# ScalarE issues row 1's first-layer weights behind two transfers of 8-byte packets; VectorE and PE in a changed order

## The chip, the core and the metric

The kernel runs on one core of a Trainium2 chip. The metric is the device time of one execution in microseconds, here the median of a few runs.

## What is computed

Eight rows (b = 0 to 7) of 256 positions with 128 features pass two conditional layers with a residual each. The experts of a row come from its eight numbers in cond_8.

```python
expert = argmax(cond[b])                      # layer 0: one of 8 experts
up, gate = x @ wu.T + bu, x @ wg.T + bg       # hidden 256
x = x + (silu(up) * gate) @ wd.T + bd
w, sel = top_k(softmax(cond[b]), 2)           # layer 1: two of 8 experts, and a shared one
x = x + sum(w[k] * ((gelu(x @ G[k]) * (x @ U[k])) @ D[k])) + shared(x)   # hidden 512
```

All arithmetic is float32 in value.

## The kernel before

**Tiling.** Features lie on the 128 partitions and the 256 positions of a row on the free axis. x of all rows stays in SBUF. A row's layer 1 is six steps s = 0 to 5, numbered n = 6b + s through the kernel: two for each of the three MLPs (the shared one, k = 0, then the two experts, k = 1 and 2), and each step makes 256 of the 512 hidden values. In rows 2 and later of layer 0, and in all of layer 1, weights and moving values are split into a float32r part "hi" and a rest "lo", and each product is three matmuls (hi·hi, lo·hi, hi·lo, product3, L731, L732 and L735; a first step's are L741 to L745). Rows 0 and 1 of layer 0 take unsplit float32 matmuls straight from the loaded weights (up0_first L754, gate0_first_rows L763, down0_first L773); each chunk of 128 outputs of those is two records in the trace.

**Engines.** PE does the matmuls. ScalarE does Silu, Tanh and Gelu, and rounds weights and activations to "hi". GpSimd subtracts to get the "lo" of the weights (L329, L335, L341, L347). VectorE subtracts to get the "lo" of hidden values (rest_h, L671), multiplies gelu(gate) by up (product, L655 and L659), and does row 0's and 1's products and residuals (product0 L623, residual0 L635). Each engine's order is written out by hand, and semaphores tie them.

**Start.** SyncE loads cond twice; VectorE finds each row's experts (L553, L555) and raises routed. SyncE then waits for routed, reads row 0's expert into a register (expert_of in the code after; L269) and issues w0 of row 0 (386.5 KB, L271), the first piece of the shared weights (256 KB, L258), w0 of row 1, the second piece, the first piece of w1 of row 0 (L288), the third piece, and so on. ScalarE issues one transfer, x of rows 0 and 1, ahead of its first table load (L415). PE does warm matmuls on zeros (L874), then in this order: up and gate of row 0, down of row 0, up and gate of row 1, and layer 1 of row 0: up1 of steps 0 and 1 and then, by step, up1(s + 2), down1(s). down0_first(1) stands in step 0 between them; up0(b + 2) and down0(b + 2) stand behind steps 1 and 5.

**Waits.** silu(0) on ScalarE (L450) takes row 0's up chunk by chunk; product0(0) takes silu and gate; residual0(0) takes the down product; round_x1 (L640) and rest_x1 (L644) make the moving values of up1(0). For step n, gelu (L471), product, round_h (ScalarE, L478) and rest_h follow one another, and down1(n) waits for rest_h(n). VectorE's layer1 issues product(n + 1) ahead of rest_h(n) at every step (L687 to L691). The values of h_hi and h_lo lie in three buffers taken in turn, and those of the steps in APART in a fourth (slot, L166). For k = 2 the up1 step waits for w1_split[2][0], which GpSimd raises after L341, and that after ScalarE's L442.

Of the kernel before, what the change touches and what calls it, by code (L numbers as in the profile page):

```python
# [21 lines left out]
E, TOP_K = 8, 2  # L22
H0, H1 = 256, 512
P = 128
C0, C1 = H0 // P, H1 // P
# [19 lines left out]
STEPS = MLPS * C1 // HALF  # L45
H_RING = 3
W0_RING = 4
GATE_RING = 2
UP_RING = 3
LAG = 2  # L50
APART = (5, 11, 23, 35)
AHEAD = 2
assert STEPS % H_RING == 0 and STEPS % GATE_RING == 0 and STEPS % UP_RING == 0

# [14 lines left out]
def program(nc, x_t, cond, w0_packed, w1_packed, shared_packed, out_t):  # L69
    ctx = ExitStack()  # L70
    with ctx:
        def sb(name, shape, dt=F32):
            return ctx.enter_context(nc.sbuf_tensor(name, shape, dt))
# [4 lines left out]
        def sem(name):  # L78
            return ctx.enter_context(nc.semaphore(name))
# [6 lines left out]
        top_i = sb("top_i", [B, E], U32)  # L86
# [42 lines left out]

        h_end = tanh0  # L130

        zeros_w = sb("zeros_w", [P, P], F32R)
        zeros_m = sb("zeros_m", [P, 512], F32R)
        table_in = sb("table_in", [P, 1])
# [12 lines left out]
        def raw0(b):  # L147
            return w0_raw[b % W0_RING]
# [79 lines left out]
        down_done = sem("down_done")  # L228
        y_done = sem("y_done")
        stored = sem("stored")  # L230
        cond_loaded = sem("cond_loaded")
        route_loaded = sem("route_loaded")
        route_v_done = sem("route_v_done")
# [5 lines left out]
        def x_piece(n):  # L239

            lo, hi = X_PIECES[n]
            return x_t[lo * S * P:hi * S * P].rearrange("(p s) -> p s", p=P)

        def chunk(t, c):
            return t[:, c * S:(c + 1) * S]
# [5 lines left out]
        def _(sp):  # L251
# [9 lines left out]
                lo, hi = X_PIECES[n]  # L261
                sp.dma_start(x[:, lo * S:hi * S], x_piece(n)).then_inc(x_loaded[n], 16)

            def load0(b):

                sp.wait_ge(routed, 1)
                if b >= W0_RING:
                    sp.wait_ge(x1_done, b - W0_RING + 1)
                expert = sp.value_load(top_i[b:b + 1, 0:1], min_val=0, max_val=E - 1)  # L269
                raw, w = raw0(b), w0_packed[bass.ds(expert, 1), :, :].rearrange("e p n -> (e p) n")  # L270
                sp.dma_start(raw[:, :], w).then_inc(w0_loaded[b % W0_RING], 16)  # L271

            def load1(b, k):

                sp.wait_ge(routed, 1)
                if b >= 2:
                    sp.wait_ge(w1_split[k][1], b - 1)
                expert = sp.value_load(top_i[b:b + 1, k - 1:k], min_val=0, max_val=E - 1)
                sp.dma_start(w1_raw[k][b % 2][:, :],
                             w1_packed[bass.ds(expert, 1), :, :].rearrange("e p n -> (e p) n")  # L280
                             ).then_inc(w1_loaded[k][b % 2], 16)

            def load1_first():

                sp.wait_ge(routed, 1)
                expert = sp.value_load(top_i[0:1, 0:1], min_val=0, max_val=E - 1)
                w, cut = w1_packed[bass.ds(expert, 1), :, :].rearrange("e p n -> (e p) n"), DOWN1 // 2
                sp.dma_start(w1_raw[1][0][:, 0:cut], w[:, 0:cut]).then_inc(w1_first_loaded, 16)  # L288
                load_shared(2)
                sp.dma_start(w1_raw[1][0][:, cut:W1], w[:, cut:W1]).then_inc(w1_loaded[1][0], 16)  # L290

            def store(b):
                sp.wait_ge(y_done, b + 1)
                sp.dma_start(out_t[b, :, :], row(x, b)).then_inc(stored, 16)

            load0(0)
            load_shared(0)
            load0(1)
            load_shared(1)
            load1_first()  # L300
            load_x(1)
            load0(AHEAD)
            load1(0, 2)
# [4 lines left out]
            for b in range(B):  # L308
# [6 lines left out]
                if b + 2 + AHEAD < B:  # L315
                    load0(b + 2 + AHEAD)
            store(B - 1)
            sp.wait_ge(stored, 16 * B)


# [92 lines left out]
        @block.scalar  # L413
        def _(act):
            act.dma_start(x[:, 0:AHEAD * S], x_piece(0)).then_inc(x_loaded[0], 16)  # L415

            def round_x(b):
                for n in (1, 2):
# [129 lines left out]
        def _(dve):  # L548
# [129 lines left out]
            def layer1(b, odd, first=False, residual=True, with0=True, last=False):  # L678

                for s in range(STEPS):  # L680
                    if last and s == STEPS - 2:
                        rest_h(b * STEPS + s, s)
                        product(b * STEPS + s + 1, b, s + 1, HALF)
                    elif last and s == STEPS - 1:
                        rest_h(b * STEPS + s, s, HALF)
                    else:
                        if s < STEPS - 1:  # L687
                            product(b * STEPS + s + 1, b, s + 1)
                        else:
                            product((b + 1) * STEPS, b + 1, 0)  # L690
                        rest_h(b * STEPS + s, s)  # L691
# [24 lines left out]
            rest_x1(0)  # L716
            rest_shared(1)
            silu(1)
            product0(1)
            product(0, 0, 0)  # L720
            layer1(0, 0, first=True)
            for b in range(1, B):
                layer1(b, b % 2, residual=b < B - 1, with0=b + AHEAD < B, last=b == B - 1)
# [4 lines left out]
        def _(pe):  # L728
# [17 lines left out]
                    cols = slice(at + P, at + 2 * P)  # L746
                    product3(chunk(bank, 1), w_hi[:, cols], w_lo[:, cols], m_hi, m_lo, True, True).then_inc(ready, 1)

            def up0_first(b):

                pe.wait_ge(w0_loaded[b], 16)
                for c in range(C0):
                    cols = slice(UP0 + c * P, UP0 + (c + 1) * P)
                    last = nc.tensor.matmul(up0_at(b, c), raw0(b)[:, cols], row(x, b), start=True, stop=True)  # L754
                    if b == 0:
                        last.then_inc(up0_first_ready, 1)
                if b:
                    last.then_inc(up0_ready, 1)

            def gate0_first_rows(b):  # L760
# [116 lines left out]
            pe.wait_ge(x_loaded[0], 16)  # L877
            up0_first(0)
            gate0_first_rows(0)
            down0_first(0)  # L880
            up0_first(1)
            gate0_first_rows(1)
            up1(0, 0, 0, first=True)
            up1(1, 0, 1)
# [48 lines left out]
```

## Time and profile before

| what | value |
|---|---|
| median of 3 runs | 128.58 us (128.52 to 128.94) |
| the profiled execution | 128.72 us, of which the span is 126.8 us |
| granted TensorE clock | 1.00 of full speed in every stretch read |
| PE busy | 122.1 us (96%), 1007 matmuls |
| ScalarE, VectorE, GpSimd busy | 100.3, 90.4 and 87.2 us |
| DMA | 18.85 MB, mean 149 GB/s |

The times in the views are microseconds from the span's start. A row of the timeline gives the start, the busy time, the engine, the line and the operation, and in brackets how long the engine had been idle and what released it. A profiled matmul's start and end overlap its neighbours', so PE's pace is read from start to start. PEld is the weight load ahead of a matmul; SPq and ACTq are the queues of SyncE and ScalarE. In the views of time, the time between span and execution (1.92 us here) isn't shown.

### The profile page before, as it was taken

The numbers are of one execution on the slowest core, as the hardware profiler recorded it, in microseconds if no ns is written. First come the engines' busy times: TensorE is split into PE (matmuls) and PEld (weight loads), VectorE is DVE, ScalarE is ACT, GpSimd is POOL, SyncE is SP. The second block draws the span as 40 slices with busy tenths as digits, with TensorE's granted clock in tenths as the row PEclk, the third lists the DMA queues.
The fourth block names the chain that finished last, engine by engine and source line by source line (L and its number), as shares of the span: only waits on it lengthen the run. The fifth ranks groups of instructions, "written<-read, shape, count | busy, mean of one in ns | idle before, by whom it ended". The sixth has DMA issues, their size and how long they took to land.

```text
span 126.8 us, 2832 instructions
## 1 busy us (share of the span) xinstructions
PE 122.1 (96%) x1007; PEld 119.0 (94%) x1007; DVE 90.4 (71%) x178; ACT 100.3 (79%) x187; POOL 87.2 (69%) x76
## 2 busy tenths in 40 slices
PE   4989999999999999999999999999999999999991
PEld 4758999999999999999999999999999999999991
DVE  3545984998639975698639975699639975758591
ACT  4479899988769976998779976998769965985660
POOL 0014989999887995699586995599666971597000
DMA  2599999386396028700683029400690010001001
GB/s 90 178 267 334 421 416 379 95 289 244 90 348 230 2 46 307 312 3 0 232 298 137 0 37 336 172 0 0 180 346 17 5 45 1 0 0 41 5 0 41
DMA packets 5790, 18.85 MB, mean 149 GB/s; under 512 B 784, under 2 KB 1808, under 8 KB 5776
## 3 DMA queue, kind: packets, MB, share of 16 engines
q1 hardware_dynamic: 5632, 18.41, 41.9%
q10 hardware_dynamic: 144, 0.26, 0.7%
q8 instruction: 8, 0.13, 0.4%
q14 instruction: 6, 0.05, 0.1%
HBM read 17.62 MB, written 1.05 MB: 147 GB/s over the span
## 4 chain that ended last, share of the span: by engine, by line
PE 91%; DMA 4%; DVE 1%; ACT 1%; SPq 1%; issue 1%; ACTq 0%
PE up_ps L732 11%; PE up_ps L735 11%; PE up_ps L731 11%; PE gate_ps L731 10%; PE gate_ps L732 10%; PE gate_ps L735 10%; PE out_ps L731 9%; PE out_ps L735 9%; PE out_ps L732 9%; DMA w_raw<-w 3%; PE up_ps L754 1%; DMA route_sb<-cond 1%; PE out_ps L773 1%; PE up_ps L773 1%; PE gate_ps L763 1%; ACT silu L450 1%
## 5 line engine op out<-in xcount | busy, mean ns | idle before, releaser
L341 POOL TENSOR_TENSOR w_lo<-w_raw,w_hi 128x512 fp32r<-128x512 f32 (+1 forms) x31 | 56.5, 1849 | 10.8 <-ACT w_hi L442 10.6
L655 DVE SCALAR_TENSOR_TENSOR up_ps<-gelu_h,mix,up_ps 128x512 f32<-128x512 f32 x31 | 23.4, 754 | 23.6 <-PE up_ps L735 22.1
L471 ACT ACTIVATE gelu_h<-gate_ps 128x512 f32<-128x512 f32 (+1 forms) x49 | 28.8, 591 | 10.8 <-PE gate_ps L735 10.5
L731 PE MATMUL gate_ps<-x_hi,w_hi 128*128 128x256 f32 x107 | 29.7, 278 | 0.0
L735 PE MATMUL gate_ps<-x_lo,w_hi 128*128 128x256 f32 x107 | 29.6, 277 | 0.0
L732 PE MATMUL gate_ps<-x_hi,w_lo 128*128 128x256 f32 x107 | 29.6, 277 | 0.0
L731 PE MATMUL up_ps<-x_hi,w_hi 128*128 128x256 f32 x107 | 29.6, 277 | 0.0
L732 PE MATMUL up_ps<-x_hi,w_lo 128*128 128x256 f32 x107 | 29.6, 277 | 0.0
L735 PE MATMUL up_ps<-x_lo,w_hi 128*128 128x256 f32 x107 | 29.6, 277 | 0.0
L671 DVE TENSOR_TENSOR h_lo<-up_ps,h_hi 128x512 fp32r<-128x512 f32 x43 | 29.4, 684 | 0.1
L442 ACT CAST w_hi<-w_raw 128x512 fp32r<-128x512 f32 (+1 forms) x31 | 26.0, 844 | 2.1 <-PE out_ps L735 2.1
L478 ACT CAST h_hi<-up_ps 128x512 fp32r<-128x512 f32 x43 | 25.1, 583 | 1.0 <-DVE up_ps L659 0.6
L731 PE MATMUL out_ps<-h_hi,w_hi 128*128 128x256 f32 x88 | 24.6, 280 | 0.0
L735 PE MATMUL out_ps<-h_lo,w_hi 128*128 128x256 f32 x88 | 24.5, 278 | 0.0
L732 PE MATMUL out_ps<-h_hi,w_lo 128*128 128x256 f32 x88 | 24.3, 276 | 0.0
L731 PEld LDWEIGHTS gate_ps<-x_hi,w_hi 128*128 128x128 f32 x107 | 20.1, 188 | 0.0
L735 PEld LDWEIGHTS up_ps<-x_lo,w_hi 128*128 128x128 f32 x107 | 20.1, 188 | 0.0
L735 PEld LDWEIGHTS gate_ps<-x_lo,w_hi 128*128 128x128 f32 x107 | 20.1, 188 | 0.0
L731 PEld LDWEIGHTS up_ps<-x_hi,w_hi 128*128 128x128 f32 x107 | 20.1, 188 | 0.0
L732 PEld LDWEIGHTS gate_ps<-x_hi,w_lo 128*128 128x128 f32 x107 | 20.1, 188 | 0.0
L732 PEld LDWEIGHTS up_ps<-x_hi,w_lo 128*128 128x128 f32 x107 | 20.1, 188 | 0.0
L731 PEld LDWEIGHTS out_ps<-h_hi,w_hi 128*128 128x128 f32 x88 | 16.5, 188 | 0.3 <-DVE h_lo L671 0.2
(102 smaller groups left out, 194.0 us busy)
## 6 DMA issues: line engine op xcount, KB each, us to landing
w_raw<-w SPq DMA_DIRECT2D x15, 768.0 KB, 5.7
w_raw<-w SPq DMA_DIRECT2D x8, 386.5 KB, 5.6
out_t<-x SPq DMA_DIRECT2D x8, 128.0 KB, 4.6
w_raw<-shared SPq DMA_DIRECT2D x3, 256.0 KB, 5.1
w_raw<-w SPq DMA_DIRECT2D x1, 512.0 KB, 5.8
x<-x_t SPq DMA_DIRECT2D x1, 512.0 KB, 7.5
x<-x_t ACTq DMA_DIRECT2D x1, 256.0 KB, 2.6
w_raw<-w SPq DMA_DIRECT2D x1, 256.0 KB, 4.8
```

The source lines that it names most:

```text
L341: nc.gpsimd.tensor_tensor(w1_lo[k][:, lo:hi], w1_raw[k][odd][:, lo:hi], w1_hi[k][:, lo:hi].bitcast(F32), ALU.subtract).then_inc(w1_split[k ...
L442: nc.scalar.copy(w1_hi[k][:, lo:hi], w1_raw[k][odd][:, lo:hi]).then_inc(w1_hi_done, 1)
L450: nc.scalar.activation(chunk(silu0[b], c), up0_at(b, c), ACT.Silu, bias=bias0(b, c)).then_inc(silu0_first, 1)
L471: nc.scalar.activation(gelu_h[s % H_RING][:, cols], gate1_ps[s % GATE_RING][:, cols], ACT.Gelu_apprx_tanh).then_inc(gelu_done, 1)
L478: nc.scalar.copy(h_hi[slot(n)][:, cols], h_at(s, parts)[:, cols]).then_inc(h_hi_done, 1)
L655: ins = nc.vector.scalar_tensor_tensor(h_at(s, parts)[:, cols], gelu_h[r][:, cols], mix[:, bass.ds(b * TOP_K + k - 1, 1)], up, ALU.mult, A ...
L671: nc.vector.tensor_tensor(h_lo[r][:, cols], h_at(s, parts)[:, cols], h_hi[r][:, cols].bitcast(F32), ALU.subtract).then_inc(h_lo_done, 1)
L731: nc.tensor.matmul(out, w_hi, m_hi, start=start, stop=False)
L732: nc.tensor.matmul(out, w_lo, m_hi, start=False, stop=False)
L735: return nc.tensor.matmul(out, w_hi, m_lo, start=False, stop=stop)
L754: last = nc.tensor.matmul(up0_at(b, c), raw0(b)[:, cols], row(x, b), start=True, stop=True)
L773: last = nc.tensor.matmul(out0_at(b), raw0(b)[:, cols], chunk(h0_at(b), c), start=c == 0, stop=c == C0 - 1)
```

## The change

ScalarE now issues, behind x of rows 0 and 1, two small transfers into a new tile "touched": from w0 and from w1 the first 8 bytes of every eighth row of all eight experts' blocks, 128 packets each. It then waits for routed, reads row 1's expert into a register and issues w0 of row 1 itself. SyncE no longer issues that transfer; its later ones move up, it reads row 0's expert once for both of row 0's loads, and at the end it waits for the two small transfers too. VectorE takes product(0) ahead of product0(1), and in steps 0 and 3 of row 0 rest_h(s) ahead of product(s + 1). PE takes the first half of row 1's up product between the gate and the down product of row 0, behind a wait for the first silu. APART is (0, 3, 11, 23, 35) where it was (5, 11, 23, 35).

```diff
--- before.py
+++ after.py
@@ -48,7 +48,7 @@
 GATE_RING = 2
 UP_RING = 3
 LAG = 2
-APART = (5, 11, 23, 35)
+APART = (0, 3, 11, 23, 35)
 AHEAD = 2
 assert STEPS % H_RING == 0 and STEPS % GATE_RING == 0 and STEPS % UP_RING == 0
 
@@ -129,6 +129,7 @@
 
         h_end = tanh0
 
+        touched = sb("touched", [P, 4])
         zeros_w = sb("zeros_w", [P, P], F32R)
         zeros_m = sb("zeros_m", [P, 512], F32R)
         table_in = sb("table_in", [P, 1])
@@ -228,6 +229,7 @@
         down_done = sem("down_done")
         y_done = sem("y_done")
         stored = sem("stored")
+        touch_done = sem("touch_done")
         cond_loaded = sem("cond_loaded")
         route_loaded = sem("route_loaded")
         route_v_done = sem("route_v_done")
@@ -240,6 +242,9 @@
 
             lo, hi = X_PIECES[n]
             return x_t[lo * S * P:hi * S * P].rearrange("(p s) -> p s", p=P)
+
+        def w0_of(expert):
+            return w0_packed[bass.ds(expert, 1), :, :].rearrange("e p n -> (e p) n")
 
         def chunk(t, c):
             return t[:, c * S:(c + 1) * S]
@@ -261,29 +266,29 @@
                 lo, hi = X_PIECES[n]
                 sp.dma_start(x[:, lo * S:hi * S], x_piece(n)).then_inc(x_loaded[n], 16)
 
-            def load0(b):
+            def expert_of(b, k):
 
                 sp.wait_ge(routed, 1)
+                return sp.value_load(top_i[b:b + 1, k:k + 1], min_val=0, max_val=E - 1)
+
+            def load0(b, expert=None):
+
                 if b >= W0_RING:
                     sp.wait_ge(x1_done, b - W0_RING + 1)
-                expert = sp.value_load(top_i[b:b + 1, 0:1], min_val=0, max_val=E - 1)
-                raw, w = raw0(b), w0_packed[bass.ds(expert, 1), :, :].rearrange("e p n -> (e p) n")
-                sp.dma_start(raw[:, :], w).then_inc(w0_loaded[b % W0_RING], 16)
+                sp.dma_start(raw0(b)[:, :], w0_of(expert if b == 0 else expert_of(b, 0))
+                             ).then_inc(w0_loaded[b % W0_RING], 16)
 
             def load1(b, k):
 
-                sp.wait_ge(routed, 1)
                 if b >= 2:
                     sp.wait_ge(w1_split[k][1], b - 1)
-                expert = sp.value_load(top_i[b:b + 1, k - 1:k], min_val=0, max_val=E - 1)
+                expert = expert_of(b, k - 1)
                 sp.dma_start(w1_raw[k][b % 2][:, :],
                              w1_packed[bass.ds(expert, 1), :, :].rearrange("e p n -> (e p) n")
                              ).then_inc(w1_loaded[k][b % 2], 16)
 
-            def load1_first():
-
-                sp.wait_ge(routed, 1)
-                expert = sp.value_load(top_i[0:1, 0:1], min_val=0, max_val=E - 1)
+            def load1_first(expert):
+
                 w, cut = w1_packed[bass.ds(expert, 1), :, :].rearrange("e p n -> (e p) n"), DOWN1 // 2
                 sp.dma_start(w1_raw[1][0][:, 0:cut], w[:, 0:cut]).then_inc(w1_first_loaded, 16)
                 load_shared(2)
@@ -293,11 +298,11 @@
                 sp.wait_ge(y_done, b + 1)
                 sp.dma_start(out_t[b, :, :], row(x, b)).then_inc(stored, 16)
 
-            load0(0)
+            first = expert_of(0, 0)
+            load0(0, first)
             load_shared(0)
-            load0(1)
             load_shared(1)
-            load1_first()
+            load1_first(first)
             load_x(1)
             load0(AHEAD)
             load1(0, 2)
@@ -315,6 +320,7 @@
                 if b + 2 + AHEAD < B:
                     load0(b + 2 + AHEAD)
             store(B - 1)
+            sp.wait_ge(touch_done, 32)
             sp.wait_ge(stored, 16 * B)
 
 
@@ -413,6 +419,12 @@
         @block.scalar
         def _(act):
             act.dma_start(x[:, 0:AHEAD * S], x_piece(0)).then_inc(x_loaded[0], 16)
+            for n, packed in enumerate((w0_packed, w1_packed)):
+                act.dma_start(touched[:, 2 * n:2 * n + 2], packed.rearrange("e (r p) n -> (e r) p n", r=P // E)[:, 0, 0:2]
+                              ).then_inc(touch_done, 16)
+            act.wait_ge(routed, 1)
+            second = act.value_load(top_i[1:2, 0:1], min_val=0, max_val=E - 1)
+            act.dma_start(raw0(1)[:, :], w0_of(second)).then_inc(w0_loaded[1], 16)
 
             def round_x(b):
                 for n in (1, 2):
@@ -683,6 +695,9 @@
                         product(b * STEPS + s + 1, b, s + 1, HALF)
                     elif last and s == STEPS - 1:
                         rest_h(b * STEPS + s, s, HALF)
+                    elif first and s in (0, SILU_AT):
+                        rest_h(b * STEPS + s, s)
+                        product(b * STEPS + s + 1, b, s + 1)
                     else:
                         if s < STEPS - 1:
                             product(b * STEPS + s + 1, b, s + 1)
@@ -716,8 +731,8 @@
             rest_x1(0)
             rest_shared(1)
             silu(1)
+            product(0, 0, 0)
             product0(1)
-            product(0, 0, 0)
             layer1(0, 0, first=True)
             for b in range(1, B):
                 layer1(b, b % 2, residual=b < B - 1, with0=b + AHEAD < B, last=b == B - 1)
@@ -746,15 +761,15 @@
                     cols = slice(at + P, at + 2 * P)
                     product3(chunk(bank, 1), w_hi[:, cols], w_lo[:, cols], m_hi, m_lo, True, True).then_inc(ready, 1)
 
-            def up0_first(b):
+            def up0_first(b, chunks=range(C0)):
 
                 pe.wait_ge(w0_loaded[b], 16)
-                for c in range(C0):
+                for c in chunks:
                     cols = slice(UP0 + c * P, UP0 + (c + 1) * P)
                     last = nc.tensor.matmul(up0_at(b, c), raw0(b)[:, cols], row(x, b), start=True, stop=True)
                     if b == 0:
                         last.then_inc(up0_first_ready, 1)
-                if b:
+                if b and chunks[-1] == C0 - 1:
                     last.then_inc(up0_ready, 1)
 
             def gate0_first_rows(b):
@@ -877,8 +892,10 @@
             pe.wait_ge(x_loaded[0], 16)
             up0_first(0)
             gate0_first_rows(0)
+            pe.wait_ge(silu0_first, 1)
+            up0_first(1, range(1))
             down0_first(0)
-            up0_first(1)
+            up0_first(1, range(1, C0))
             gate0_first_rows(1)
             up1(0, 0, 0, first=True)
             up1(1, 0, 1)
```

## Rows read from the trace of the kernel before

**Rows 1.** the page's head: length of the profiled span

```profile
span 126.8 us, 2832 instructions
```

**Rows 2.** the chain that ended last, 0 to 12 us: start, duration, what

```profile
3.50 3.21 DMA w_raw<-w
...
6.85 0.69 PE up_ps L754 x2
...
7.62 0.85 ACT silu L450 x2
...
8.50 0.50 DVE h_first L623
...
9.04 1.13 PE out_ps L773 x4
10.17 0.90 PE up_ps L754 x4
```

**Rows 3.** busy time of each engine in stretches; clock, DMA share, GB/s last

```profile
3.10:4.40 1.30, 1.30 (x5) 1.02 (x4) 0.34 (x5) 0.00 (x0) 0.00 (x0) 1.00 0.04 10
4.40:5.40 1.00, 1.00 (x4) 0.81 (x3) 0.64 (x7) 0.39 (x2) 0.00 (x0) 1.00 0.85 213
5.40:6.90 1.50, 1.22 (x4) 0.55 (x3) 1.26 (x8) 1.35 (x2) 0.00 (x0) 1.00 1.09 322
12.00:20.00 8.00, 8.00 (x67) 7.89 (x66) 5.79 (x12) 7.43 (x16) 7.40 (x7) 1.00 1.02 414
30.00:50.00 20.00, 20.00 (x179) 20.00 (x178) 14.74 (x27) 16.07 (x32) 16.79 (x17) 1.00 0.50 164
33.60:34.60 1.00, 1.00 (x11) 1.00 (x10) 0.41 (x1) 1.00 (x3) 0.92 (x2) 1.00 0.95 197
```

**Rows 4.** SyncE's timeline: start, duration, issue

```profile
5.08 0.34 SPq L271 DMA_DIRECT2D w_raw<-w  x1
```

**Rows 5.** PE's weight loads, 8 to 12 us

```profile
9.04 0.73 PEld L773 LDWEIGHTS out_ps<-h_first,w_raw 128*128 128x128 f32 x4 [0.63 <-DVE h_first L623]
9.93 0.73 PEld L754 LDWEIGHTS up_ps<-x,w_raw 128*128 128x128 f32 x4 [0.17 <-DMA w_raw<-w]
...
11.55 0.19 PEld L741 LDWEIGHTS gate_ps<-x_hi,w_hi 128*128 128x128 f32 x1
```

**Rows 6.** ScalarE's timeline to 26 us

```profile
0.72 0.38 ACTq L415 DMA_DIRECT2D x<-x_t  x1
1.13 1.28 ACT L530 ACT_TABLE_LOAD   x1 [1.13 <-PEq L926]
4.99 0.26 ACT L530 ACTIVATE top_e<-top_d 128x64 f32<-128x64 f32 x1 [2.58 <-DVE top_d L569]
...
7.62 0.47 ACT L450 ACTIVATE silu<-up_ps,w_raw 128x256 f32<-128x256 f32 x1 [0.86 <-PE up_ps L754]
...
17.51 1.59 ACT L442 CAST w_hi<-w_raw 128x1024 fp32r<-128x1024 f32 x2
```

**Rows 7.** VectorE's timeline to 26 us

```profile
11.05 0.43 DVE L644 TENSOR_TENSOR x_lo<-x,x_hi 128x256 fp32r<-128x256 f32 x1
...
15.87 0.69 DVE L671 TENSOR_TENSOR h_lo<-up_ps,h_hi 128x512 fp32r<-128x512 f32 x1
...
23.42 0.75 DVE L655 SCALAR_TENSOR_TENSOR up_ps<-gelu_h,mix,up_ps 128x512 f32<-128x512 f32 x1
24.07 0.69 DVE L671 TENSOR_TENSOR h_lo<-up_ps,h_hi 128x512 fp32r<-128x512 f32 x1
```

**Rows 8.** GpSimd's timeline to 26 us

```profile
12.75 1.29 POOL L347 TENSOR_TENSOR w_lo<-w_raw,w_hi 128x512 fp32r<-128x512 f32 x1
...
18.65 5.10 POOL L341 TENSOR_TENSOR w_lo<-w_raw,w_hi 128x1024 fp32r<-128x1024 f32 x3 [0.43 <-ACT w_hi L442]
```

**Rows 9.** PE's timeline, one wait in row 0's step 3

```profile
24.52 0.28 PE L735 MATMUL up_ps<-x_lo,w_hi 128*128 128x256 f32 x1
24.81 0.39 PE L731 MATMUL out_ps<-h_hi,w_hi 128*128 128x256 f32 x1
```

## The prediction

> **What bounds the kernel now.** I read the coarse stretches first, to see which engine is full and from when; then the chain that ended last, for what stands ahead of that; then each engine's own timeline, for who is nearly late. From 12 us on, PE is busy in the whole of every stretch shown, while VectorE, ScalarE and GpSimd are not all full [rows 3]. So the time is PE's work plus what delays its beginning, plus a few waits inside row 0. The beginning is a chain without slack: w0 of row 0 is issued at 3.50 and takes 3.21 to land, PE starts at 6.85, silu at 7.62, product0 at 8.50, and row 0's down product at 9.04 [rows 2]. Call PE's start s = 6.85. Two openings show. PE's weight loads stand idle for 0.63 ahead of the down product and for 0.17 more for w0 of row 1 [rows 5], which SyncE issues only at 5.08 [rows 4].
>
> **The order on PE.** Four records of row 1's up product take 0.90 in the chain [rows 2], so its first half is 0.45. The change puts it into the opening of 0.63 [rows 5]: 0.45 off, and the down product still starts at about s + 2.19, provided that w0 of row 1 has landed by then. With that weight in place the 0.17 ahead of it goes too; part of it lies under running matmuls, so I take 0.12, with 0 and 0.17 as ends. What is late next? PE now reaches layer 1 of row 0 (weight load at 11.55 [rows 5]) about 0.57 sooner, at 10.98. Its first moving value is ready when VectorE starts the rest of x1 at 11.05 [rows 7]; but the real pace there is set by matmuls in flight, whose last one in the chain ends later than the load of the next starts, so I cost this at 0.0, with 0.1 as its upper end. Up1 of step 2 needs GpSimd's L347, which starts at 12.75 and takes 1.29 [rows 8], to 14.04. PE comes to it two steps of twelve matmuls behind the first: 67 records in 8.00 us are 0.119 each, less as some are missing, so 24 times 0.117, or 2.8. Row 1's up records end at 11.07 in the chain [rows 2], its four gate records 0.9 later, so the first step starts near 11.8 before and 11.2 now, and step 2 at 14.0: a new wait of 0.05, between 0 and 0.15.
>
> **The order on VectorE.** In row 0's step 0 rest_h(0) came at 15.87, behind product0(1), product(0) and product(1) [rows 7]. Done at 16.56, it would be about 0.2 late for a PE that arrives 0.6 sooner. The new order takes it ahead of product(1), whose like lasts 0.75, and product(0) ahead of the pair of product0(1) lets ScalarE round sooner. So this edit earns nothing by itself; it keeps 0.2 from being given back. In step 3 there is a wait to be won: PE's matmul at 24.52 is followed by the next at 24.81 [rows 9], 0.29 where 0.12 is the pace, hence 0.17 lost. It waits for rest_h(3), 24.07 with 0.69, which stood behind product(4), 23.42 with 0.75 [rows 7]. Exchanged, rest_h(3) ends some 0.65 sooner, at 24.1, and PE would arrive at 24.64 less 0.57, or 24.07. So 0.15 off, ends 0 and 0.17. product(4), now later by 0.69, is wanted by down1(4) two steps on; more than a step of PE (1.4 us) hides it. APART changes only which buffer holds two steps' hidden values: 0, with 0.1 either way, as no row shows buffers of differing speed.
>
> **GpSimd and ScalarE behind it.** GpSimd starts L341 for k = 2 at 18.65 after waiting 0.43 for ScalarE's L442 at 17.51 [rows 6, 8]. PE wants that piece 0.6 sooner too. ScalarE had waited for product(0) and product(1); with product(0) first, its roundings move up by about 0.4 and L341 with them. So at worst 0.2 of the gain is lost there, and 0 at best; I take 0.05. Sum of all orders: -0.45 -0.12 +0.05 -0.15 +0.05 = -0.62; with the ends, -0.8 to -0.1.
>
> **What ScalarE's transfers cost ScalarE.** One issue is 0.38 [rows 6]. The two small ones run from 1.10 to about 1.9, ahead of routed; the expert's register is read as on SyncE, so w0 of row 1 goes out near 3.5 and ends its issue near 3.9. The table load (1.13, lasting 1.28 [rows 6]) stands behind all this, 3.9 to 5.2. ScalarE had been idle for 2.58 up to 4.99 [rows 6], so this exponential is late by about 0.25; silu had 0.86 of idle ahead of it [rows 6], which takes it. Nothing on the path, up to 0.6 of further delay. SyncE's later issues move up by one transfer and two register reads; nobody on PE's path waits for them here.
>
> **What decides: when w0 of row 0 lands.** In 4.40 to 5.40 the DMA engines are busy for 0.85 but move only 213 GB/s, then 322, and later, with work queued, 414 [rows 3]. w0 of row 0 is 396 kB; so it is over on average at 5.4 + 183/322 = 5.97 and lands at 6.71 [rows 2]. Queued data that came at once would take 396/414 = 0.96, to 5.36: 0.6 sooner. The small packets read from every expert's block ahead of time, when the DMA engines are idle (share 0.04 at 3.10 to 4.40 [rows 3]). If what makes the first microsecond slow is the first access to a place, they remove it. But now w0 of row 1 goes out at the same moment. Both, 792 kB, shared evenly, end at 4.4 + 792/414 = 6.31 if the slow start is gone (+0.35 against 5.97), and at 5.4 + (792 - 213)/322 = 7.2 if it isn't (+1.2). In the first case, part of the 0.74 between average end and landing is the spread of single engines held up at their beginning, and should shrink by some 0.3. So s moves by 0 in the first case and by +1.2 in the second, and by -0.6 if w0 of row 0 is served first at full rate.
>
> Here the Trainium skill speaks against the change. "DMA: Bandwidth & Descriptors", section "Issuing engines are not separate DMA queues", says that transfers from different engines run on the same 16 DMA engines and interleave, and that a second issuer saves only issue time. By that rule the loss is the second rival's below, 129.1 where nothing is warmed.
>
> **Forecast.** s unchanged, orders -0.62, and a little for the shorter stall of later transfers, not counted: span 126.8 - 0.62 = 126.18 [rows 1]; with the 1.92 around it 128.1; the median stands 0.14 under the profiled execution (128.58 against 128.72), so 127.96, say 127.9.
>
> **Rivals.**
> First, w0 of row 0 is served first and quick: s at -0.6, and 127.3. For it: SyncE has no small transfers ahead on its queue. Against: both wait for one signal and should issue within 0.1.
> Second, slower: the two loads share the engines and the small packets warm nothing. Place: landing of w0 of row 0; price +1.2; net +0.58, and 129.1. It decides once s is later by more than 0.62. For it: at 33.60 a transfer starts at only 197 GB/s [rows 3]; by SyncE's order it is row 3's first w1, and the seeded inputs give rows 1 and 3 the same expert 4, so its block had been read. A slow start isn't bound to a first reading alone; it may belong to a queue that starts from empty. Against: there other transfers of whole blocks lie between the two readings, here only cond.
> Third, the small packets do half of it: s at +0.6, and the orders' gain is just given back, 128.6.
> Fourth, the change doesn't do what it says: w0 of row 1 lands after s + 1.72. PE then stands before row 0's down product, which it never did, and each microsecond counts in full. Its landing took until about 9.9 from 5.08 [rows 4, 5], 4.8; from 3.50 that gives 8.3, just in time. It needs no case of its own: where it is later, it falls under the second.
>
> **Chances.** Forecast with orders at work and s near 6.85: 0.50. Quick: 0.10. Half: 0.20. Slower: 0.20. About 0.3% (0.39 us) is what a measurement of this kernel can tell from no change; so the first two are faster, 0.60, the half case is the same, 0.20, and the rest slower, 0.20. The range goes from the quick case, 127.2, to the slower one, 129.1.
>
> **What would show it.** In the changed profile: ScalarE's issue of w0 near 3.5; PE's first L754 at 6.85 give or take 0.2, and if it comes at 7.3 or later, the sharing has won; over 300 GB/s in 4.40 to 5.40 if the small packets work, about 210 if not; a pair of L754 records ahead of L773 with hardly any idle time between; the wait behind 24.52 gone. The forecast is wrong if row 0's down product comes later than 9.3, or if GpSimd's L341 makes PE wait for more than 0.2 at k = 2.

## The result, and the profile after

| | before | after |
|---|---|---|
| median | 128.61 us | 130.31 us (129.47, 129.72, 130.91 and 131.05) |
| ratio, with 95% interval | | 1.012 [1.008, 1.017] |
| the profiled execution, and its span | 128.72 us, 126.8 us | 129.47 us, 127.6 us |

The change made the kernel slower. The four executions fall in two pairs: the two near 129.6 had a granted TensorE clock of 1.00, the two near 131.0 one of 0.987. The profiled one is of the first pair, so its span shows 0.8 us of the loss and not the rest. (The ratios of all comparisons here leave disturbed executions out; the medians don't.)

The chain that ended last, after the change, at its beginning (start, duration, what; it answers to [rows 2]):

```profile
3.49 4.54 DMA w_raw<-w
8.04 0.14 issue
8.17 0.67 PE up_ps L769 x2
8.84 0.43 PE gate_ps L769 x2
9.27 0.43 PE gate_ps L778 x2
9.71 0.43 PE up_ps L778 x2
10.14 0.43 PE up_ps L769 x2
10.57 0.94 PE out_ps L788 x4
```

Row 0's w0 lands 4.54 after its issue, where it took 3.21, and PE starts at 8.17 where it started at 6.85: 1.32 later. Behind it, half of row 1's up product (10.14) now stands ahead of the down product (10.57 in the chain, which counts from the end of the matmul before), as the change has it, with no idle piece between. Silu and product0 have left the chain.

Busy time by stretch, PE first, granted clock, DMA share and GB/s last (it answers to [rows 3]):

```profile
3.10:4.40 1.30, 1.30 (x5) 1.02 (x4) 0.32 (x5) 0.56 (x1) 0.00 (x0) 1.00 0.13 11
4.40:5.40 1.00, 1.00 (x4) 0.81 (x3) 0.55 (x6) 0.98 (x2) 0.00 (x0) 1.00 0.88 155
5.40:6.90 1.50, 1.28 (x3) 0.46 (x2) 1.27 (x7) 1.48 (x2) 0.00 (x0) 1.00 0.92 336
6.90:8.10 1.20, 0.00 (x0) 0.00 (x0) 0.23 (x2) 0.01 (x1) 0.00 (x0) 1.00 1.03 398
12.00:20.00 8.00, 8.00 (x63) 7.72 (x62) 6.99 (x15) 7.72 (x16) 6.51 (x7) 1.00 1.03 415
```

The first microsecond of loads moves 155 GB/s where it moved 213, the next stretch 336 against 322, and from 6.9 on 398: the DMA engines are full, and PE does nothing at all from 6.9 to 8.1. It isn't an idle queue that row 0's w0 waits for, but its own turn among full ones.

The queue of ScalarE and what follows on it, then SyncE's (they answer to [rows 6] and [rows 4]):

```profile
1.16 0.93 ACTq L423 DMA_DIRECT2D touched<-w  x2
3.44 0.37 ACTq L427 DMA_DIRECT2D w_raw<-w  x1
3.84 1.28 ACT L542 ACT_TABLE_LOAD   x1 [3.84 <-issue]
5.14 0.26 ACT L542 ACTIVATE top_e<-top_d 128x64 f32<-128x64 f32 x1
...
8.95 0.47 ACT L462 ACTIVATE silu<-up_ps,w_raw 128x256 f32<-128x256 f32 x1 [2.04 <-PE up_ps L769]
```

```profile
3.49 0.34 SPq L278 DMA_DIRECT2D w_raw<-w  x1
3.88 0.91 SPq L263 DMA_DIRECT2D w_raw<-shared  x2
4.97 0.34 SPq L293 DMA_DIRECT2D w_raw<-w  x1
```

Row 1's w0 is issued at 3.44, 0.05 ahead of row 0's. ScalarE's table load moved to 3.84, its exponential to 5.14, 0.15 later than before, and silu had 2.04 of idle ahead of it: none of that is in the path.

PE's weight loads (they answer to [rows 5]), and PE in row 0's step 3 (it answers to [rows 9]):

```profile
8.14 0.30 PEld L769 LDWEIGHTS up_ps<-x,w_raw 128*128 128x128 f32 x2 [2.19 <-issue]
...
9.76 0.41 PEld L769 LDWEIGHTS up_ps<-x,w_raw 128*128 128x128 f32 x2
10.36 0.73 PEld L788 LDWEIGHTS out_ps<-h_first,w_raw 128*128 128x128 f32 x4 [0.19 <-DVE h_first L635]
...
12.41 0.19 PEld L756 LDWEIGHTS gate_ps<-x_hi,w_hi 128*128 128x128 f32 x1
```

```profile
25.31 0.28 PE L750 MATMUL up_ps<-x_lo,w_hi 128*128 128x256 f32 x1
25.43 0.28 PE L746 MATMUL out_ps<-h_hi_apart,w_hi 128*128 128x256 f32 x1
```

From PE's start to layer 1 it is 12.41 - 8.17 = 4.24, where it was 11.55 - 6.85 = 4.70: 0.46 gained. In step 3 the matmuls now start 0.12 apart, where 0.29 stood: the 0.17 is gone. The first matmul behind that wait had also taken longer, and up to the gate product behind it the gain is 0.28. So PE is 0.51 late there (26.13 against 25.62), and 0.34 late at 30.91 against 30.57; what makes up this last 0.17 isn't traced. One wait is new, ahead of up0(3) (start to start 0.33 where 0.12 is the pace), and GpSimd ends what it waits for at 33.84 + 1.31 = 35.15:

```profile
34.87 0.28 PE L750 MATMUL out_ps<-h_lo,w_hi 128*128 128x256 f32 x1
35.20 0.39 PE L746 MATMUL up_ps<-x_hi,w_hi 128*128 128x256 f32 x1
```

```profile
33.84 1.31 POOL L335 TENSOR_TENSOR w_lo<-w_raw,w_hi 128x512 fp32r<-128x512 f32 x1
```

In the kernel before, the same step (there L329) ended at 34.34 and PE came to it at 34.65, 0.3 later:

```profile
33.02 1.32 POOL L329 TENSOR_TENSOR w_lo<-w_raw,w_hi 128x512 fp32r<-128x512 f32 x1
```

In the changed kernel the chain that ended last now stands on GpSimd, one piece behind the other with only 0.75 of issue time between, from the first of these two lines to the second:

```profile
13.49 0.62 POOL sigmoid L374
...
33.89 1.27 POOL w_lo L335
```

So GpSimd sets how much of PE's gain in row 0 counts. The wait costs 0.35 in all: PE is 0.33 late ahead of it (34.30 against 33.97) and 0.68 late at the gate product behind it (36.01 against 35.33), and it stays so up to the last matmul (124.58 against 123.90). In sum PE starts 1.32 later and ends 0.68 later; the span is 0.8 longer.

### The profile page after: what moved, and what is told of

Read it like the earlier page. It is cut to its first block, busy times and chain, and to the rows that moved or that the text cites. A ratio compares the mean times of both kernels' runs of the same rounds, so it can differ in the third digit from the quotient of the medians.

```text
span 127.6 us, 2835 instructions
## 1 busy us (share of the span) xinstructions
PE 121.7 (95%) x1007; PEld 118.8 (93%) x1007; DVE 90.3 (71%) x178; ACT 100.3 (79%) x187; POOL 87.1 (68%) x76
## 4 chain that ended last, share of the span: by engine, by line
PE 73%; POOL 16%; DMA 5%; DVE 2%; issue 1%; SPq 1%
POOL w_lo L347 9%; PE up_ps L746 9%; PE up_ps L747 9%; PE up_ps L750 9%; PE gate_ps L747 8%; PE gate_ps L750 8%; PE gate_ps L746 8%; PE out_ps L750 7%; PE out_ps L747 7%; PE out_ps L746 7%; DMA w_raw<-w 4%; POOL w_lo L335 3%; POOL w_lo L353 2%; DMA route_sb<-cond 1%; POOL w_lo L341 1%
## 5 line engine op out<-in xcount | busy, mean ns | idle before, releaser
L347 POOL TENSOR_TENSOR w_lo<-w_raw,w_hi 128x512 fp32r<-128x512 f32 (+1 forms) x31 | 56.5, 1846 | 10.7 <-ACT w_hi L454 10.4
L683 DVE TENSOR_TENSOR h_lo<-up_ps,h_hi 128x512 fp32r<-128x512 f32 x42 | 28.7, 684 | 0.1
L490 ACT CAST h_hi<-up_ps 128x512 fp32r<-128x512 f32 x42 | 24.5, 583 | 0.5 <-DVE up_ps L667 0.4
L750 PE MATMUL out_ps<-h_lo,w_hi 128*128 128x256 f32 x86 | 23.9, 278 | 0.0
L747 PE MATMUL out_ps<-h_hi,w_lo 128*128 128x256 f32 x86 | 23.7, 276 | 0.0
L746 PE MATMUL out_ps<-h_hi,w_hi 128*128 128x256 f32 x86 | 23.7, 276 | 0.0
L750 PEld LDWEIGHTS out_ps<-h_lo,w_hi 128*128 128x128 f32 x86 | 16.1, 188 | 0.1
```

The source lines that it names most:

```text
L347: nc.gpsimd.tensor_tensor(w1_lo[k][:, lo:hi], w1_raw[k][odd][:, lo:hi], w1_hi[k][:, lo:hi].bitcast(F32), ALU.subtract).then_inc(w1_split[k ...
L490: nc.scalar.copy(h_hi[slot(n)][:, cols], h_at(s, parts)[:, cols]).then_inc(h_hi_done, 1)
L683: nc.vector.tensor_tensor(h_lo[r][:, cols], h_at(s, parts)[:, cols], h_hi[r][:, cols].bitcast(F32), ALU.subtract).then_inc(h_lo_done, 1)
L746: nc.tensor.matmul(out, w_hi, m_hi, start=start, stop=False)
L747: nc.tensor.matmul(out, w_lo, m_hi, start=False, stop=False)
L750: return nc.tensor.matmul(out, w_hi, m_lo, start=False, stop=stop)
```

## The experiments

All times are medians; a ratio compares with the kernel before, run on the same chip in the same session, and stands with its 95% interval. "Landing" is of row 0's w0, in the profiled execution.

**Without the small packets (e1).**

```diff
-            for n, packed in enumerate((w0_packed, w1_packed)):
-                act.dma_start(touched[...], packed...[:, 0, 0:2]).then_inc(touch_done, 16)
...
-            sp.wait_ge(touch_done, 32)
```

> The changed kernel without its two transfers of 8-byte packets; everything else stays. Theory (row 1's w0 on ScalarE's queue shares the DMA engines with row 0's w0, and the small packets do little): w0 of row 0 lands near 8.0 us as in the changed kernel (8.04), PE's first L754-type matmul near 8.2, and the time stays within 0.5 us of the changed kernel's, 129.5 to 131. Rival A (the small packets themselves hold up the DMA engines): it lands near 7.0 and the time falls to about 128.4. Rival B (they speed up the loads, only not enough): it lands later still, 8.5 or more, and the time rises by 0.5 or more.

130.16 us, ratio 1.010 [1.006, 1.014]; landing 8.23; executions at 129.45 to 129.61 at full clock, and three of twelve at 130.9 to 131.1 with 0.987. These are the two groups seen with the packets, within 0.15. Three more executions belong to neither: 130.72, 132.46 and 132.89, all with a mean clock of 0.998 or more and without a profile. The theory held, both rivals fall.

**Only the small packets (e2).**

```diff
             act.dma_start(x[:, 0:AHEAD * S], x_piece(0)).then_inc(x_loaded[0], 16)
+            for n, packed in enumerate((w0_packed, w1_packed)):
+                act.dma_start(touched[...], packed...[:, 0, 0:2]).then_inc(touch_done, 16)
```

> The kernel before with the two transfers of 8-byte packets on ScalarE behind x, and nothing else of the change. Theory (they warm nothing that matters): w0 of row 0 lands at 6.7 as before, 128.6 within 0.2 us. If they take the slow start away: it lands at about 6.1 and the time falls to 128.0. If they hold the engines up: it lands at 7 or later and the time rises by 0.3 or more.

128.97 us against 128.86, ratio 1.001 [0.999, 1.003]. The windows of its profile:

```profile
3.10:4.40 1.30, 1.30 (x5) 1.01 (x4) 0.32 (x5) 0.29 (x1) 0.00 (x0) 1.00 0.14 11
4.40:5.40 1.00, 1.00 (x4) 0.81 (x3) 0.64 (x7) 0.37 (x2) 0.00 (x0) 1.00 0.71 207
5.40:6.90 1.50, 1.36 (x4) 0.57 (x3) 1.26 (x8) 1.37 (x2) 0.00 (x0) 1.00 1.03 348
```

207 GB/s in the first microsecond, as 213 without them, and the landing at 6.68 against 6.71. Reading 8 bytes of every eighth row of all blocks ahead of time takes none of the slow start away.

**Only the orders (e3).** The change's orders of PE and VectorE and its APART, row 1's w0 back on SyncE as third transfer, no small packets.

```diff
             load0(0, first)
             load_shared(0)
+            load0(1)
             load_shared(1)
```

> The kernel before with the change's orders of VectorE and PE and its APART, row 1's w0 issued by SyncE third as before and no small packets; SyncE reads row 0's expert once for both its loads. Row 1's w0 landed at about 9.9 in the kernel before, and PE now wants it ahead of row 0's down product, at about 8.6. Theory (the wait stands in the path): PE waits until 9.9, the down product starts near 10.3 instead of 9.04, and after the orders' gain the time is about 129.2. Rival (the load lands sooner when nothing else is changed, or the orders' gain is larger): 128.6 or less.

129.12 us, ratio 1.002 [1.000, 1.004]. The chain that ended last:

```profile
5.08 4.40 DMA w_raw<-w
...
9.62 0.67 PE up_ps L763 x2
10.28 0.88 PE out_ps L782 x4
```

As the theory had it, PE stands until row 1's w0 lands at 9.48, and the order that should save 0.45 loses 0.3 in sum, little more than the noise. The new PE order needs the early load; the early load is what costs.

**Longer warm-up (e4).**

```diff
-WARM = 11
+WARM = 14
```

> The changed kernel with 14 warm matmuls on zeros instead of 11; they end near 7.9 us instead of 6.6, so PE idles for 0.3 instead of 1.6 us ahead of its first real matmul. Theory (the executions of 130.9 and 131.1 us come from a clock that fell after PE had been idle; those had a mean granted clock of 0.987): the granted clock is 1.00 in every run and all of them lie near 129.5. Rival (the spread has another cause): clocks of 0.987 and times near 131 remain in about half of the runs.

129.57 us, ratio 1.005 [1.003, 1.007]; all twelve executions between 129.41 and 130.20, none with a clock below 0.997. Landing 8.08. The expectation had the warm matmuls end near 7.9; the profile has them end at 7.13, so PE's idle time ahead of its first real matmul is only cut from 1.49 to 1.08. Still the executions near 131 are gone: 0 of 12, where the changed kernel had 2 of 4 and e1 3 of 12. That speaks for the idle time as their cause, with few executions, and e11 below speaks against it as the only one.

**Only row 1's w0 on ScalarE's queue (e5).** All orders as before the change.

```diff
 act.dma_start(x[:, 0:AHEAD * S], x_piece(0)).then_inc(x_loaded[0], 16)
+act.wait_ge(routed, 1)
+second = act.value_load(top_i[1:2, 0:1], min_val=0, max_val=E - 1)
+act.dma_start(raw0(1)[:, :], w0_packed[bass.ds(second, 1), ...]).then_inc(w0_loaded[1], 16)
```

> The kernel before, with only the issue of row 1's w0 moved from SyncE to ScalarE behind x; no small packets, all orders as before. Theory (sharing delays row 0's w0): it lands at 8.0 to 8.2 instead of 6.7, PE idles for over 2 us ahead of it, and with the old orders the time is about 129.9 at full clock, some executions 1.4 us longer with a granted clock of 0.987. Rival (the late landing needs SyncE's other loads moved up as well): it lands below 7.4 and the time is 129.0 or less.

131.32 us, ratio 1.017 [1.012, 1.021]; the quickest execution, at full clock, 129.86. Landing 8.00: this one edit, which also lets SyncE's later loads move up (e6 looks at that), does the whole delay. Four of six executions had a clock of 0.984 or 0.987, the profiled one among them, and it shows what that is:

```profile
8.10:9.60 1.50, 1.46 (x4) 1.29 (x5) 0.00 (x0) 0.45 (x1) 0.00 (x0) 0.61 1.05 406
9.60:12.00 2.40, 2.40 (x7) 1.52 (x6) 0.83 (x2) 2.07 (x4) 1.00 (x1) 0.53 1.05 404
```

```profile
8.00 0.14 issue
8.14 0.91 PE up_ps L756 x2
9.05 0.85 PE gate_ps L756 x2
9.90 0.85 PE gate_ps L765 x2
10.76 0.85 PE up_ps L765 x2
```

The granted clock (third from the end in the windows) is 0.61 and 0.53, and each pair of records takes 0.85 where the changed kernel's took 0.43: PE runs at 1.2 GHz, half its 2.4, from about 8.5 to beyond 11.6. This execution is 1.6 longer than the quickest. The changed kernel's two long ones have no profile, but the same mean clock of 0.987 and 1.4 more: most likely this is their other 1.4 us too.

**Row 1's w0 late (e6).** The changed kernel, with ScalarE's issue behind its exponential, at 5.90.

> The changed kernel with ScalarE's issue of row 1's w0 behind its exponential, at about 5.5 us instead of 3.44. Theory (sharing): row 0's w0 lands at 6.7 as in the kernel before, PE starts near 6.85 and never sees 0.987; what remains open is whether row 1's w0 lands by 8.6. If it does, 128.1; if it lands at 9.5, PE waits for it ahead of row 0's down product and the time is 129.0. Rival (SyncE's loads moved up delay row 0's w0 too): it still lands at 7.5 or later and the time is 129 or more.

133.34 us, ratio 1.035 [1.031, 1.038]. Chain:

```profile
5.90 6.12 DMA w_raw<-w
...
12.16 0.75 PE up_ps L769 x2
```

Row 0's w0 no longer was the trouble (PE's first real matmul at 7.11), so SyncE's loads moved up account for at most 0.26 of the 1.32. But I had row 1's landing at 9.5 at the latest, and it was 12.02, though it was issued on a queue of its own, 0.5 behind the last of four more pieces of SyncE's. The single landings aren't seen; but the GB/s of this profile add up to an estimated 2.5 MB from 4.4 to 12.0, more than row 1's w0 and all five pieces that SyncE had issued ahead of it (1.8 MB), so they can all have come in first. PE's weight loads stood for 3.45 ahead of row 1's up product and with it the down product, and all executions had a clock of 0.987 or 0.974.

**Row 1's w0 second, on the same queue (e7).**

```diff
             load0(0, first)
+            load0(1)
             load_shared(0)
```

> The change's orders, no small packets, and row 1's w0 issued by SyncE right behind row 0's, on the same queue, ahead of the first shared piece. Theory (one queue serves its transfers in order, so nothing is shared): row 0's w0 lands at 6.7, row 1's at about 8, in time for PE at 8.6, and the orders earn their 0.5: 128.1. Rival (any transfer close behind delays the first): row 0's lands at 7.2 or later and nothing is gained, 128.6 or more.

129.32 us, ratio 1.004 [1.002, 1.006]. Both w0 came in time (silu at 7.87, and PE waited for silu and no longer for a load). But a new wait had taken their place:

```profile
7.87 0.47 ACT L456 ACTIVATE silu<-up_ps,w_raw 128x256 f32<-128x256 f32 x1 [1.09 <-PE up_ps L763]
...
9.95 0.62 ACT L532 CAST w_hi<-w_raw 128x512 fp32r<-128x512 f32 x1 [1.24 <-DMA w_raw<-shared]
```

The shared piece, now third, lands at 9.9, and the rounding that needs it stands on ScalarE ahead of a table load and of all that follows. My expectation had left that piece out; the time is as long as the rival's, but not for its reason. Nor is one queue tested apart from the distance in time: SyncE reads row 1's expert in between, and the two w0 go out 1.1 apart.

**A third of the bytes (e8).** Without small packets, ScalarE's early transfer cut to the up columns, 131 of 396 kB, the rest third on SyncE.

```diff
-act.dma_start(raw0(1)[:, :], w0_of(second)).then_inc(w0_loaded[1], 16)
+act.dma_start(raw0(1)[:, 0:H0], w0_of(second)[:, 0:H0]).then_inc(w0_up_loaded, 16)
```

> The changed kernel without small packets, and ScalarE's early issue cut to the 256 up columns of row 1's w0 (131 of 396 kB); SyncE issues the other columns third, as the kernel before issued the whole. Theory (the delay is the bytes shared): row 0's w0 is late by a third of 1.4, about 0.45, and lands near 7.2; 128.6 to 128.8. Rival (the delay is one of packets taken in turn, 128 on either queue whatever their size): it lands at 7.5 to 8.0 and the time is 129 or more.

129.08 us, ratio 1.003 [1.000, 1.007]. Landing 7.50, 0.79 late: neither the 0.45 of bytes alone nor the 1.3 of packets taken in turn. Half the executions, at 128.64 to 128.83, the profiled one among them, are where the bytes' theory put the time, or just above; one is at 129.33, and five are at 130.39 to 131.08, two of them with a clock of 0.987 and three with 1.00. The size matters, but isn't all.

**The first shared piece early (e9), and the same with the old orders (e10).** ScalarE issues the first shared piece behind x; SyncE row 0's w0, then row 1's.

```diff
 act.dma_start(x[:, 0:AHEAD * S], x_piece(0)).then_inc(x_loaded[0], 16)
+act.dma_start(w1_raw[0][0][:, 0:DOWN1 // 2], shared_packed[:, 0:DOWN1 // 2]).then_inc(shared_loaded[0], 16)
```

> The change's orders; ScalarE issues, behind x, the first shared piece (256 KB, needs no routing) where the change had its small packets and row 1's w0; SyncE issues row 0's w0 and row 1's right behind it. Theory (a gap in the DMA engines' work at 3.1 to 4.4 us can carry 262 kB at 414 GB/s in 0.63 us, and one queue doesn't share): row 0's w0 lands at 6.5 to 6.7, row 1's at about 8.7, the shared piece before 4.5, so the 9.9 us landing that bound the run with row 1's w0 second is gone; 128.1. Rival (the early piece holds up row 0's w0 or cond): row 0's lands at 7.2 or later, 128.7 or more.

> The same transfers in the same places, but the orders of VectorE and PE and the APART of the kernel before. Theory (PE's order earns 0.45, VectorE's 0.15): this is 0.5 slower than with the change's orders, at 128.5 to 128.6. Rival (the gain is all in the transfers): the two are equal within 0.1.

e9: 128.68 us, ratio 0.999 [0.996, 1.002]; e10: 129.17 us, 1.002 [1.000, 1.004]. The orders are worth 0.49 here, as expected. The early piece isn't free: landing is 7.26 in e10's profile, 0.55 late (e7, where row 1's w0 also stood right behind, had silu only 0.25 late); its first loads move 163 GB/s at 4.4 to 5.4. In e9's profile the early piece also holds up the load that the routing waits for (1.82 to land where it took 1.35), so that row 0's w0 is issued at 4.00 instead of 3.50 and lands at 7.15. The rival of e9 holds in part, for cond as for w0.

**The shared piece beside row 0's w0 (e11).**

> The change's orders, SyncE as in the run with the early shared piece, but ScalarE issues the shared piece behind its wait for routed and a register read, at about 3.45, where the change issued row 1's w0. Theory A (bytes shared are what costs): 262 kB on the other queue delay row 0's w0 by 0.63, to 7.3. Theory B (what costs beside bytes is the slow beginning of a block on either queue, which holds the engine for both): the shared piece began without one in the kernel before, 365 GB/s right away, so 0.63 or less, while 131 kB of row 1's w0 cost 0.79. Rival C (a second queue costs about 0.8 to 1.4 whatever it carries): 7.5 or later. Time 128.4 to 128.8 by A and B, 129 or more by C.

128.94 us, ratio 1.001 [0.998, 1.004]. Landing 7.07, 0.36 late, with 262 kB beside it, less than the 0.79 that 131 kB of row 1's w0 cost. Neither bytes nor a fixed price orders these runs, so A and C fall; B agrees but isn't proved by it, as the shared piece was also issued 0.2 sooner here. The profiled execution is one of two at 130.32, and shows something that the granted clock doesn't:

```profile
7.21 1.19 PE up_ps L765 x2
8.40 0.85 PE gate_ps L765 x2
```

```profile
8.10:9.60 1.50, 1.50 (x5) 1.14 (x5) 0.00 (x0) 0.78 (x2) 0.00 (x0) 1.00 1.03 380
```

From the second on each pair takes 0.85, the pace of e5's at 1.2 GHz, until about 11, while the granted clock reads 1.00; and PE had been idle for only 0.53 ahead of it, where the changed kernel's idled for 1.49 and ran at full pace. So a mean clock of 1.00 doesn't prove that an execution was free of the slow stretch, and the idle time just ahead doesn't decide it alone.

**Row 1's w0 staggered (e12), and the whole change with only that (e13).**

```diff
 second = act.value_load(top_i[1:2, 0:1], min_val=0, max_val=E - 1)
+act.wait_ge(cond_loaded, 16)
 act.dma_start(raw0(1)[:, :], w0_of(second)).then_inc(w0_loaded[1], 16)
```

> The changed kernel without small packets, ScalarE reading row 1's expert as before but issuing its w0 only when cond has landed, at about 4.1 us instead of 3.44; that puts its second table load to about 7.4, just ahead of silu. Theory (the damage is done while the two loads run side by side, and one of 396 kB needs about 1.2 us at the rates seen): row 0's w0 lands at 6.8 to 7.2 instead of 8.04, row 1's near 8, PE idles too little for the clock to fall, 128.2 to 128.5. Rival (a second queue costs its full price whenever it starts ahead of the landing): row 0's w0 lands at 7.6 or later, 129.0 or more, with some executions at a granted clock of 0.987.

> The changed kernel whole, small packets too, with the one edit that ScalarE issues row 1's w0 only when cond has landed. Theory (the change lost by issuing the two loads at once, and the small packets do nothing): row 0's w0 lands at 6.6 to 6.8, most executions at 128.0 to 128.3, as without the small packets. Rival (the small packets help once nothing shares): row 0's w0 lands at 6.3 or earlier, most executions below 127.9.

e12: 128.28 us, ratio 0.998 [0.996, 1.001], seven of twelve at 128.02 to 128.29. e13: 128.78 us, ratio 1.000 [0.998, 1.002], seven of twelve at 128.01 to 128.86. With 0.8 between the two issues the loss of 1.7 is gone from the changed kernel, small packets and all, and no execution had a clock below 0.998. Row 0's w0 is back at its old place: PE's first real matmul at 6.70 and 6.81. The small packets again bring nothing; rather, e13 missed its expectation, as only one execution was at 128.3 or below and not most of them. It ran on another chip than e12, so that isn't put down to the packets. A third of the executions stay at 129.2 or more; both profiles are of that kind:

```profile
4.35 6.18 DMA w_raw<-w
...
10.67 0.67 PE up_ps L766 x2
```

Issued at 4.35, row 1's w0 lands at 10.53, and not near 8 as expected (10.22 in e13). SyncE issues the first two shared pieces in 3.89 to 4.80. PE's pairs take 0.43 in both profiles, though it idled for about 1.8 ahead of 10.67: these two long executions are no matter of the clock. In both, row 1's w0 came so late that it can't have been in row 0's way; the short executions have no profile.

**Row 1's w0 ahead of the second shared piece (e14).**

```diff
             load_shared(0)
+            sp.wait_ge(top_d_done, 1)
             load_shared(1)
```

> The changed kernel without small packets, row 1's w0 issued when cond has landed (4.35 us), and SyncE waiting for VectorE's top_d (4.96) ahead of the second shared piece, which it issued at 4.36, in the same instant as ScalarE's. In the profiled execution of the staggered kernel row 1's w0 began at 6.7 and landed at 10.5, and that execution was among the four of twelve at 129.2 or more. Theory (those are executions in which the second shared piece came ahead of row 1's w0): row 1's w0 begins at 5.9 or earlier and lands by 8.7, nearly all executions at 128.0 to 128.3. Rival (the long ones come from slow packets in row 1's own load, or from the clock): as many executions at 129 or more as before.

128.05 us, ratio 0.994 [0.993, 0.996], the quickest kernel here, faster than both. Five of six executions at 127.93 to 128.40. Its chain:

```profile
3.49 3.42 DMA w_raw<-w
...
7.05 0.92 PE up_ps L767 x2
...
9.27 0.43 PE up_ps L767 x2
9.70 0.94 PE out_ps L786 x4
```

Row 0's w0 lands at 6.92 and row 1's is there when PE asks for it at 9.27 (its landing isn't seen, only that nobody waited). Here row 1's w0 was issued at 4.20, 0.7 behind row 0's, and row 0's w0 landed 0.21 later than in the kernel before. This is how the theory wanted it, and it shows that the two loads can be had in time together. But one of the six was still at 130.24, where four of twelve were at 129.2 or more: with six executions it isn't shown that the new wait took any of the long ones away, nor whether that one was late by the order of the loads or by the clock.

## Why the prediction was wrong

**The step that failed** is "s moves by 0 in the first case", and the choice of that case: that the small packets would take away the slow start, so that two loads would need no longer than one. e2 measured their effect by itself, 0.03 at the landing and 0.1 in the wrong direction in the time. I had the evidence against it among my own rows, the slow start at 33.60 of a block already read [rows 3], and gave the case half the chance; for it I had only that the DMA engines had room for the packets. Room shows that a transfer is cheap, not that it does something.

**The rival that came true** is the second, sharing without warming. Its price was +1.2 at the landing; the profile shows 1.33, and e5 shows it with that edit alone (1.29). Its time, 129.1, was 0.4 short of the executions at full clock, 129.5: 0.13 of that from the landing, 0.1 from the orders, and 0.14 from the allowance between a profiled execution and the median, which didn't apply. That the price was so near is in part luck. It came from bytes shared evenly, with the rates of 4.4 to 6.9 counted as row 0's w0 alone, while SyncE's shared piece, issued at 3.88, was already under way in them; and bytes alone don't order e8 (131 kB beside it, 0.79 late) and e11 (262 kB, 0.36 late). What is shown is that a second w0 issued within 0.1 delays the first by 1.3; how the engines divide the time between two queues stays open. The Trainium skill's rule, in "DMA: Bandwidth & Descriptors", section "Issuing engines are not separate DMA queues", was the one to follow, and the changed kernel's trace agrees: 155 GB/s at 4.4 to 5.4, less than the 213 before, and a landing 1.33 later.

**What no case held** is the clock. I wrote that PE would start 1.2 late and didn't ask what PE does meanwhile. It idles from the end of its warm matmuls, 6.7, to 8.2, and in some executions the clock halves for some 3 us, as e5's profile shows, another 1.4: the median of four then lies between two groups. This is what puts it outside my range, whose slow end of 129.1 had no such term. The Trainium skill, in "TensorE: Matmul & The Clock Gate", section "What's actually happening", gives 1.2 GHz as the clock of an array that has been idle; e5's windows agree (0.61 and 0.53 granted, 2.16 of idle ahead), and e4, which cuts the idle time to 1.08, never shows a mean below 0.997. But e11's execution ran at that pace after 0.53 of idle, and e12's didn't after 1.8, so when it falls isn't settled by these runs.

**PE's order**: 0.45 and 0.12 expected, 0.46 seen to layer 1. **VectorE's order**: 0.15 expected; 0.17 seen between the two matmuls, 0.28 with what follows. **New waits behind them**: I allowed 0.05 for L347 and 0.05 for L341; what came is 0.35 at up0(3), on GpSimd's L335. PE had 0.3 to spare there before, so any larger gain in row 0 had to run into it: this is a limit of the orders that the sum left out. The sum -0.62 became -0.64 at the last matmul and -0.5 in the span, -0.49 by e9 against e10. Its nearness is luck too, as PE's order earned 0.11 less and the waits cost 0.25 more than I had put down, which is made up by 0.13 more at step 3, by 0.17 that isn't traced and by smaller differences. **ScalarE's cost**: nothing in the path, right, the exponential late by 0.15 instead of 0.25. **APART** was not tried alone. **The fourth rival**, row 1's w0 late for PE, was held for no case of its own; in the changed kernel it wasn't late, but in e3, e6 and e12 it is just what bound the kernel.

## What to carry to other kernels

Ahead of the first matmul, a load that the start waits for should have the DMA engines to itself: here a second load issued beside it cost 1.3 us of landing, one issued 0.7 to 0.85 us later at most 0.2. A PE that is made to wait there can pay twice, once for the wait and once in clock, so the warm-up's length should be tried again with every change of the first landing. A gain on the busiest engine ends where the next engine's chain begins, here GpSimd's at 35.2. And a transfer that is meant to warm something is tested alone, in the kernel without the rest, before it carries an argument.

## What the runs showed of the hardware

- A queue of its own doesn't bring a load in sooner. Row 1's w0 on ScalarE's queue, issued at 5.90 behind five of SyncE's pieces, landed 6.12 later; issued at 4.35, 6.18 later in a profiled execution of 130.0, while most were near 128.2; issued at 3.44 it was in before PE asked for it.
- The slow start of the loads isn't tied to a block that hasn't been read: 213 GB/s without and 207 with 8 bytes of every eighth row of all blocks read ahead, and 197 at 33.60 for a block that had been read [rows 3]. With 262 kB of shared weights just ahead of row 0's w0 (e10) it was 163. What it is tied to stays open.
- The clock can fall in one execution and not in the next of the same program, with the same idle time ahead: 0.984 or 0.987 in 3 of 12 for e1 and 4 of 6 for e5, a mean that stands for some 3 us at half speed and 1.4 to 1.6 us of time. In e11's profile the matmuls ran at the half pace while the granted clock read 1.00.
